# A fused Mamba layer and channel-mix layer on eight cores: dense jobs of tiles 4 to 11 in a new order, transposes over two tiles, B loads moved, a fifth VectorE delta*B pair in tiles 5 to 12

### What does this kernel compute?

```python
# x: (8, 4096, 1024); d_inner 2048, 16 states per channel
def mamba(x):                                   # per batch element
    u, z = split(x @ in_proj_w.T)               # 2 x 2048 channels
    u = silu(causal_depthwise_conv4(u))
    x_dbl = u @ x_proj_w.T                      # 17 columns
    dt_in, B = x_dbl[..., :1], x_dbl[..., 1:]   # B: 16 columns
    delta = softplus(dt_in * dt_w[:, 0] + dt_b)
    A = -exp(A_param)
    def step(h, inp):                           # over 4096 time steps
        d_t, b_t = inp
        h = exp(A * d_t[..., None]) * h + d_t[..., None] * b_t[:, None, :]
        return h, einsum('bdn,bn->bd', h, b_t)
    y = scan(step) + u * D_param
    return (y * silu(z)) @ out_w.T + out_b

def ffn(x):
    xr = mu_r * x + (1 - mu_r) * x_prev         # x_prev: x one time step earlier
    xk = mu_k * x + (1 - mu_k) * x_prev
    return sigmoid(xr @ W_r) * (square(relu(xk @ W_k)) @ W_v)

x = layernorm(x + mamba(x))
x = layernorm(x + ffn(x))
```

### Which lines change?

`dve_pairs` gives VectorE five delta*B pairs in tiles 5 to 12 of every chunk and four in the others, where it was five in every odd tile and four in every even one. In TensorE's job order, `u` of slots 5 to 7 goes ahead of everything else in the slot, and ScalarE copies it in the same slot (after decay 11) instead of at the start of the next; in slot 4 the halves of `out` and of `u` alternate. The eight transposes of slot 6 are spread over slots 6 and 7, and the `k` jobs move from slots 7 to 10 to slots 8 to 11, with their ScalarE work and weight loads. The load of B's pair 1 for the next chunk is issued earlier in the last slot of a chunk, GpSimd's first operations of a chunk's slot 0 are in a new order, VectorE's first residual of a slot goes ahead of scan pair 6, and the load of the next chunk's `x` moves from slot 0 to slot 2. No operation is added or removed.

```diff
--- before.py
+++ after.py
@@ -36,31 +36,36 @@
 
 def dve_pairs(g):
 
-    return 4 + g % 2
+    return 5 if 5 <= g % KE <= 12 else 4
 
 
 def dve_before(g):
 
-    return 4 * g + g // 2
+    return 4 * g + 8 * (g // KE) + min(max(g % KE - 5, 0), 8)
 
 
 def jobs_of(c, m):
 
     jobs = []
+    if live(c + 1) and 5 <= m <= 7:
+        jobs += [("u", c + 1, 2 * m - 8), ("u", c + 1, 2 * m - 7)]
     if live(c - 1):
-        if 1 <= m <= 4:
+        if 1 <= m <= 3:
             jobs += [("out", c - 1, m - 1, 0), ("out", c - 1, m - 1, 1)]
-        if m == 6:
-            jobs += [("x1t", c - 1, k) for k in range(KD)]
-        if 7 <= m <= 10:
-            jobs += [("k", c - 1, 2 * m - 14), ("k", c - 1, 2 * m - 13)]
+        if m in (6, 7):
+            jobs += [("x1t", c - 1, k) for k in range(4 * m - 24, 4 * m - 20)]
+        if 8 <= m <= 11:
+            jobs += [("k", c - 1, 2 * m - 16), ("k", c - 1, 2 * m - 15)]
     if live(c + 1) and m == 12:
         jobs += [("xp", c + 1)]
     if live(c - 1) and m >= 12:
         jobs += [("r", c - 1, m - 12, 0), ("r", c - 1, m - 12, 1),
                  ("v", c - 1, m - 12, 0), ("v", c - 1, m - 12, 1)]
-    if live(c + 1) and 4 <= m <= 11:
-        jobs += [("u", c + 1, 2 * m - 8), ("u", c + 1, 2 * m - 7)]
+    for h in range(2):
+        if live(c - 1) and m == 4:
+            jobs += [("out", c - 1, 3, h)]
+        if live(c + 1) and (m == 4 or 8 <= m <= 11):
+            jobs += [("u", c + 1, 2 * m - 8 + h)]
     if 0 <= c * KE + m + 1 < TILES:
         jobs += [("z", c * KE + m + 1)]
     if live(c + 1) and 4 <= m <= 11:
@@ -369,6 +374,8 @@
             if m == KE - 1 and live(c + 1):
                 load_B(c + 1, 0)
             save(4)
+            if m == KE - 1 and live(c + 1):
+                load_B(c + 1, 1)
             if m == 12 and live(c + 1):
                 w.wait_ge(*readout("xp", c + 1))
                 w.wait_ge(d_xd, (c + 1) * 16)
@@ -381,8 +388,6 @@
                 sync.dma_start(out=s_dtin[:], in_=xd_row[(c + 1) % 2][0:1, :].partition_broadcast(128)
                                ).then_inc(d_dtin, 16)
             save(5)
-            if m == KE - 1 and live(c + 1):
-                load_B(c + 1, 1)
             save(6)
             if m == KE - 1 and live(c + 1):
                 load_B(c + 1, 2)
@@ -399,9 +404,9 @@
                     w.wait_ge(d_cast_o, 16 * 16)
                     w.wait_ge(d_wb, wb_v(c - 1, m) - 16)
                     sync.dma_start(out=s_wb[:], in_=wout_bf[m]).then_inc(d_wb, 16)
-                if 6 <= m <= 9:
+                if 7 <= m <= 10:
                     for i in range(2):
-                        kt = 2 * m - 12 + i
+                        kt = 2 * m - 14 + i
                         if kt >= 2:
                             w.wait_ge(*full("k", c - 1, kt - 2))
                         elif c >= 2:
@@ -780,12 +785,12 @@
 
             before = (c - 1, m - 13) if m >= 13 else (c - 2, 3) if m == 0 else (-1, 0)
             exp(0)
-            if ahead and 5 <= m <= 12:
+            if ahead and (m == 5 or 9 <= m <= 12):
                 u_copy(c + 1, 2 * m - 10)
             if live(before[0]):
                 r_ln(*before, 1)
             exp(1)
-            if ahead and 5 <= m <= 12:
+            if ahead and (m == 5 or 9 <= m <= 12):
                 u_copy(c + 1, 2 * m - 9)
             if live(before[0]):
                 r_sigmoid(*before, 1)
@@ -811,6 +816,9 @@
             exp(11)
             if 0 <= g + 1 < TILES:
                 delta_psum(g + 1)
+            if ahead and 5 <= m <= 7:
+                u_copy(c + 1, 2 * m - 8)
+                u_copy(c + 1, 2 * m - 7)
             if post and m == 5:
                 rstd(0, c - 1)
             for n in range(12, 16):
@@ -818,9 +826,8 @@
                 i = n - 12
                 if post and m == 5:
                     norm1(c - 1, i)
-                if post and m == 6:
-                    x1_copy(c - 1, 2 * i)
-                    x1_copy(c - 1, 2 * i + 1)
+                if post and m in (6, 7):
+                    x1_copy(c - 1, 4 * m - 24 + i)
                 if live(c - 2) and m == 0:
                     if i == 0:
                         rstd(1, c - 2)
@@ -828,14 +835,14 @@
                         norm2(c - 2, i - 1)
                     if i == 3:
                         norm2(c - 2, 3)
-                if post and 7 <= m <= 10:
+                if post and 8 <= m <= 11:
                     if i == 1:
-                        k_relu(c - 1, 2 * m - 14)
+                        k_relu(c - 1, 2 * m - 16)
                     if i == 2:
-                        k_square(c - 1, 2 * m - 14)
+                        k_square(c - 1, 2 * m - 16)
                     if i == 3:
-                        k_relu(c - 1, 2 * m - 13)
-                        k_square(c - 1, 2 * m - 13)
+                        k_relu(c - 1, 2 * m - 15)
+                        k_square(c - 1, 2 * m - 15)
                 if post and m >= 12:
                     if i == 0:
                         r_exp(c - 1, m - 12, 0)
@@ -1002,10 +1009,10 @@
                 scans(g, 5)
             if m == 0 and live(c - 2):
                 mean_scaled(1, c - 2)
+            if live(c - 1) and 1 <= m <= 4:
+                residual(c - 1, m - 1, 0)
             if on:
                 scans(g, 6)
-            if live(c - 1) and 1 <= m <= 4:
-                residual(c - 1, m - 1, 0)
             if 0 <= g + 1 < TILES:
                 times_b(g + 1, 0)
                 times_b(g + 1, 1)
@@ -1070,19 +1077,26 @@
             if 1 <= g <= TILES:
                 times_h(g - 1, 6)
                 times_h(g - 1, 7)
-            if live(c):
+            if live(c) and m == 0:
+                times_h(g, 0)
+                times_h(g, 1)
+                times_b(g, 4)
+                times_b(g, 5)
+                times_h(g, 2)
+            elif live(c):
                 if dve_pairs(g) == 4:
                     times_b(g, 4)
                 times_h(g, 0)
                 times_b(g, 5)
                 times_h(g, 1)
                 times_h(g, 2)
+            if live(c):
                 times_b(g, 6)
                 times_h(g, 3)
                 times_b(g, 7)
                 times_h(g, 4)
                 times_h(g, 5)
-            if m == 0 and live(c) and live(c + 1):
+            if m == 2 and live(c) and live(c + 1):
                 load_x(c + 1)
             if c == 0 and m < 12:
                 cast_z(m + 4)
```

### What does the profiler show before the change?

How to read it: one execution, slowest core, us unless ns; L and a number is a source line. 1 busy time by engine, 2 the same in 40 slices (tenths; PEclk the granted TensorE clock), 3 DMA queues, 4 the chain that set the end, 5 groups by cost and what they waited for, 6 DMA issues and landing times.

```text
span 3999.0 us, 52652 instructions; the slowest of 8 cores (3976.9 to 3999.0 us)
## 1 busy us (share of the span) xinstructions
PE 2656.2 (66%) x11520; PEld 1363.2 (34%) x11520; DVE 3377.5 (84%) x3336; ACT 2495.8 (62%) x4020; POOL 3456.2 (86%) x1551
## 2 busy tenths in 40 slices
PE   2545655777676775867666776767757776756767
PEld 0212222333333343433433333433433333422445
DVE  0388888989998999989998999989999899999921
ACT  1477765677656765577666766567656766566613
POOL 1399999899898998999898998999998998999910
PEclk7657756788778987788878986888977887867879
DMA  8555324122241225222341324222241222311223
GB/s 115 125 91 109 92 57 112 52 70 68 89 112 47 73 63 139 52 59 69 93 106 44 86 65 113 78 57 66 76 121 54 68 71 87 97 31 34 71 95 116
DMA packets 416232, 322.39 MB, mean 81 GB/s; under 512 B 310176, under 2 KB 335140, under 8 KB 407216
## 3 DMA queue, kind: packets, MB, share of 16 engines
q1 hardware_dynamic: 401536, 293.18, 26.3%
q0 software_dynamic: 14384, 25.83, 5.3%
HBM read 318.21 MB, written 42.75 MB: 90 GB/s over the span
## 4 chain that ended last, share of the span: by engine, by line
DVE 28%; issue 23%; POOL 18%; PE 15%; DMA 7%; ACT 7%; DVEq 1%; SPq 1%; POOLq 0%; ACTq 0%
DVE s_h L899 20%; POOL s_hb L1065 14%; PE p_d L462 11%; DVE s_bd L880 5%; POOL s_bp L1056 4%; PE p_Y L462 3%; DMA s_state<-s_h 2%; ACT p_a L636 2%; DMA s_cd<-cd_bf 2%; DVE s_stat L941 1%; DVEq L88 1%; DMA s_B<-xd_row 1%; PE p_d L533 1%; ACT s_xm L702 1%; DVE s_xm L919 1%
## 5 line engine op out<-in xcount | busy, mean ns | idle before, releaser
L1065 POOL TENSOR_TENSOR s_hb<-s_h,s_B 128x1024 fp32r<-128x1024 f32 x1024 | 2395.7, 2360 | 172.7 <-PE p_Y L462 112.5
L636 ACT ACTIVATE p_a<-s_dl,s_A 128x512 f32<-128x512 f32 x2048 | 1396.2, 686 | 833.2 <-DVE s_h L899 830.9
L899 DVE TENSOR_TENSOR_SCAN s_h<-p_a,s_state,s_bd 128x512 f32<-128x512 f32 x1152 | 1396.8, 1266 | 32.0 <-DVE s_bd L880 18.0
L462 PE MATMUL p_Y<-s_hb,s_identr 128*128 128x512 f32 x2048 | 915.8, 535 | 759.4 <-POOL s_hb L1065 758.1
L1056 POOL TENSOR_TENSOR s_bp<-s_dl,s_B 128x1024 f32<-128x1024 f32 x448 | 1059.5, 2365 | 119.9 <-DMA s_B<-xd_row 113.2
L899 DVE TENSOR_TENSOR_SCAN s_h<-p_a,s_state,s_bp 128x512 f32<-128x512 f32 x896 | 1083.2, 1264 | 74.0 <-POOL s_bp L1056 43.1
L880 DVE TENSOR_TENSOR s_bd<-p_dl,s_B 128x1024 f32<-128x1024 f32 x576 | 677.2, 1213 | 155.0 <-ACT p_dl L657 144.1
L462 PEld LDWEIGHTS p_Y<-s_hb,s_identr 128*128 128x128 f32 x2048 | 400.6, 232 | 1108.8 <-issue 1076.8
L462 PE MATMUL p_d<-s_xbf,s_wz 128*128 128x512 bf16 x1024 | 360.3, 462 | 31.3 <-DVE s_xm L919 26.2
L636 ACT ACT_TABLE_LOAD x128 | 164.2, 1283 | 279.8 <-DVE s_h L899 279.8
L462 PE MATMUL p_d<-s_xbf,s_win 128*128 128x512 bf16 x1024 | 273.4, 411 | 87.4 <-DMA s_win<-win_bf 61.1
(11 more groups left out here) (63 smaller groups left out, 1966.6 us busy)
## 6 DMA issues: line engine op xcount, KB each, us to landing
s_win<-win_bf SPq DMA_DIRECT2D x128, 256.0 KB, 4.9
s_wz<-win_bf SPq DMA_DIRECT2D x128, 256.0 KB, 2.8
s_B<-xd_row SPq DMA_DIRECT2D x64, 512.0 KB, 5.6
s_wb<-wout_bf SPq DMA_DIRECT2D x32, 1024.0 KB, 5.1
s_wk<-wk_bf SPq DMA_DIRECT2D x64, 512.0 KB, 4.4
s_wb<-wr_bf SPq DMA_DIRECT2D x32, 1024.0 KB, 5.3
s_cd<-cd_bf SPq DMA_DIRECT2D x128, 128.0 KB, 2.6
s_state<-s_h SPq DMA_DIRECT2D x1024, 1.0 KB, 1.9
```

The lines of the kernel that those rows point to most:

```text
L462: return pe.matmul(out, lhsT, rhs, start=first, stop=last, skip_group_check=True)
L636: act.activation(p_a[(g * N + n) % 3][:], s_dl[g % 2][:], AF.Exp, scale=s_A[:, i:i + 1]).then_inc(a_exp, 1)
L899: dve.tensor_tensor_scan(out=h_of(g, p)[:, j, :], data0=p_a[(g * N + n) % 3][:], data1=b_of(g, p)[:, j, :], initial=s_state[:, i:i + 1], o ...
L1065: pool.tensor_tensor(out=s_hb[q % 2][:], in0=h_of(g, p)[:], in1=s_B[p][:], op=OP.mult).then_inc(g_hb, 1)
```

### How long did it take before?

| what | value |
|---|---|
| median of 3 runs | 4004.47 us (4002.15 to 4019.09) |
| profiled execution, its own time | 4000.52 us |
| span of the profiled core (the slowest) | 3999.0 us |
| spans of the eight cores | 3976.9 to 3999.0 us |
| VectorE (DVE) busy | 3377.5 us, 84% of the span |
| GpSimd (POOL) busy | 3456.2 us, 86% |
| ScalarE (ACT) busy | 2495.8 us, 62% |
| TensorE (PE) busy | 2656.2 us, 66% |
| mean granted TensorE clock, eight cores | 0.793 to 0.810 |

### What did the forecast say?

GpSimd (busy 428 of 458 us a chunk) and VectorE (421) were taken to bound the tiles in turn. Gains of 3, 1 to 2 and 6 us made about 10 us a chunk, 80 us in all: 3925 us, range 3875 to 3985.

### Faster or slower?

Faster: a run takes 3.2% less time than it did.

The changed kernel takes 3878.8 us (median of 4 runs, 3872.03 to 3886.97) against 4007.89 us for the kernel before in the same comparison: a ratio of 0.9677, 95% interval 0.9649 to 0.9704, or 129 us less. The profiled execution took 3884.1 us, with spans of 3857.0 to 3882.6 us. In some executions the cores of one die show a lower mean granted TensorE clock than those of the other (0.72 to 0.79 against about 0.80) and the time is up to 30 us longer, so where this weighs in a median the text also gives the figure "at an even clock", from the executions in which the dies' median clocks lie within 0.02 of each other (for the changed kernel 3872.0 and 3873.5 us).

What follows compares the result with a forecast made beforehand.

Steps and rivals of the forecast that it cites:

- neither busy total changes, so only idle time can go: Whole chunk of 458 us: GpSimd stays busy 428 us, VectorE 421 us; only idle time and their balance can change.
- slots 4 to 7, put at 6 us a chunk: Stretch of 93.8 us, both engines busy only about 78 us: has most to give, 6 us of the 15.
- slot 4's wait: Slot 5's gate waits 6.03 us, since TensorE holds state sums behind convolutions waiting for ScalarE's copies.
- half of the transposes, with `u` copied in its own slot: Slots 4 to 7: halving the transposes ahead of state sums and copying u in its slot should save 6 us.
- the start of a chunk, put at 1 to 2 us: Slots 0 to 4: only part of GpSimd's 4.65 us wait for B is gained, 1 to 2 us.
- the pair split: Five VectorE pairs in tiles 5 to 12: 1 to 2 us for each stretch behind slot 7, 3 us together.
- near 132 us: Slots 7 to 12: two or three GpSimd operations of 2.35 us fewer bring GpSimd and VectorE level there.
- The strongest way to the other side: Transposes behind u's copy and k in slot 11 delay state sums: 4035 us; slower by over 0.5%, chance 0.08.

### Why was the prediction right, and where its terms were off?

The main cause: in slots 4 and 6 TensorE no longer stands still on PSUM banks ahead of its state sums, so that GpSimd and VectorE behind them are no longer held back; GpSimd's waits for TensorE's sums fell from 112.5 to 52.2 us in all on the profiled core. The new job order made alone took the kernel from 4001.7 to 3948.3 us, 53 us of the gain. With only slot 4's order put back, the changed kernel went from 3878.8 to 3922.5 us (27 us at an even clock, where the two dies' granted TensorE clocks lie within 0.02). With only the `u` jobs of slots 5 to 7 put back behind the transposes, which then stand still in two slots instead of one, it went to 3962.2 us (81 us at an even clock). The second cause is the start of a chunk, 42 us when made alone (0.9891). The new split of delta*B pairs between VectorE and GpSimd is the smallest, 12 us when made alone (0.9962), 22 us at an even clock. Together 129 us, 0.9677 (0.9649 to 0.9704). The `k` jobs' later slots and the earlier residual were not tried by themselves.

- **Right: neither busy total changes, so only idle time can go.** VectorE's and GpSimd's busy times moved by under 0.2%. The forecast of 80 us less had the sign and the largest part right, put the chunk's start last where it came second, and was too small; the measured 129 us is near the edge of the range (3878.8 us, low end 3875 us). That it lies inside is partly luck: two terms were too small, and about 10 us a chunk were multiplied by eight chunks, where six gained about 18 us each, the first 1.7 and the last 7.5 us.
- **Too small: slots 4 to 7, put at 6 us a chunk.** It measured 9.3 us (95.0 to 85.7 us, mean of five chunks). The forecast took 6 of the 15 us that VectorE and GpSimd each stood idle there. In fact two waits of TensorE, 5.24 us in slot 4 and 6.03 us in slot 6, had gone almost whole into the periods, which fell by 4.0 us in slot 4 (33.4 to 29.4) and by 4.8 us in slot 6 (31.8 to 27.0). Shorter waits stayed in the changed kernel, 2.73 us in slot 4 and 0.81 us in slot 6, later in the slots.
- **Wrong mechanism for slot 4's wait.** The 6.03 us for which VectorE's gate of slot 5 waits was put down to convolutions waiting for ScalarE's copies. The trace of before has TensorE waiting there for VectorE's residual on the second half of `out`, whose bank `z` needs, and with only slot 4's order put back a 5.78 us wait of that kind returned and the period was 33.2 us. A convolution did wait for a copy one slot later, 7.54 us, the longest of all, and it cost almost nothing: slot 5's period went from 29.9 to 29.2 us, and back to 29.9 us when `u` was put back and the wait returned.
- **Half wrong: "half of the transposes, with `u` copied in its own slot".** The halving did nothing: with all eight transposes in slot 6 the kernel took 3878.9 us, the same as the changed one. The place of `u`, with its copy in the same slot (the two were only tried together), did it all. With `u` first, the transposes start when ScalarE's copies, which come late in its slot, are near; with `u` behind them the halved transposes stood still in two slots instead of one (8.91 and 7.76 us in one chunk), and slots 6 and 7 went to about 32.5 us each.
- **Too small: the start of a chunk, put at 1 to 2 us.** Alone it measured 5.1 us a chunk (458.6 to 453.5 us), 42 us in all. Only the 4.65 us for which GpSimd waits for B had been counted. Filling that wait alone, by a new order of GpSimd's operations, gave 10 us in all, since slot 1 then paid: `x`'s load was now issued ahead of `out`'s weights instead of behind them, the DMA engines were full (a share of 1.05), the weights landed after 14.3 us, TensorE waited 7.80 us for them and a scan 5.18 us for a 1 KB state save. The load of `x` two slots later and the earlier load of B were worth about 32 us more, the difference of two runs. The Trainium skill's page "DMA: Bandwidth & Descriptors" says in "Issuing engines are not separate DMA queues" that DMAs issued by different engines end up on the same 16 DMA engines and interleave; the trace agrees, since beside the load that GpSimd issues a DMA of SyncE's is slow (`out`'s weights landed after 14.3 us, and after 6.8 us with that load moved).
- **About right: the pair split**, put at 3 us a chunk in the three stretches outside slots 4 to 7. Alone it brought 12 us by the medians and 22 us at an even clock (2.8 us for each of the 8 chunks), and taken out of the changed kernel it cost 27 us (31 us at an even clock). From slot 7 to slot 12 the two engines did come level, at 126.3 and 128.0 us busy; the forecast's "near 132 us" is not what its own terms give (132.6 us less two operations of 2.35 us), and that stretch only went from 133.2 to 132.1 us.
- **The strongest way to the other side did not come.** `k` in slot 11 ahead of the full slot 12 left slot 12's period at 28.1 us (27.8 before). The transposes behind `u` did wait for its copy, 12 times in the run for 26.8 us in all and 3.8 us at most, but without cost: slot 7, which has the longer of these waits, stayed at 25.6 us (25.5 before).

Open: how much of the chunk start's gain belongs to the load of `x` and how much to the load of B's pair 1; and whether the pair split is worth more behind the other parts than alone (31 and 22 us at an even clock, from few executions).

### What carries over to other kernels?

With few PSUM banks in rotation, the order of an in-order engine's jobs decides who waits: put a job that must wait for a bank that another engine reads late behind jobs whose banks are read early, so that urgent sums behind it are not held. Judge a wait by the period around it, not by its length: 6.03 us of TensorE's idle time cost 4.8 us in one slot, and 7.54 us cost under 1 us in the slot before. When a wait on data is filled with other work, look at the next slot too: here the time saved came back as a collision of transfers until the big load was moved as well.

### What was not expected of the hardware?

State saves of 1 KB, median 1.9 us from issue to landing over the run before, made a scan wait 5.18 us while the DMA engines' share was 1.05: around there, in the run with GpSimd's new order alone, they landed 1.8 to 15.0 us after issue. The Trainium skill's page "DMA: Bandwidth & Descriptors" gives, under "Anatomy of one DMA — SWDGE (gpsimd) path", about 2 us as the fixed cost of a DMA issued by GpSimd. SyncE issues these saves, and their median of 1.9 us is close to it.
